# Random-feature attention and window attention in one kernel: VectorE's statistics and bias addition reordered, the denominators' constant added on ScalarE

## What was changed

- ScalarE adds the constant 1e-6 to the denominators (a_rd), behind the keys' exponential and ahead of the square of the next batch; VectorE did it before.
- On VectorE the bias addition (a_y) moves behind the xn2 operands, the first half of the statistics of xa (moments) moves ahead of the copies into kvb, and the second halves of all three statistics (merged) stand together at the end of the step, in the order a_y, xa, a_x1.
- SyncE issues the first loads of hs for the first window attention one step earlier, and those for the second ahead of the last step of the feed-forward network; TensorE gets a wait that keeps its first transposition of hs behind the use of the same bank.

```diff
+        def moments(src, st, st_sem):
+            for t in range(TPB):
+                nc.vector.bn_stats(st[:, t, :], src[:, t, :]).then_inc(st_sem, 1)
+
+        def merged(st, mv, mv_sem):
+            for t in range(TPB):
+                i = nc.vector.bn_aggr(mv[:, t, :], st[:, t, :])
+            i.then_inc(mv_sem, 1)
...
+            if on.behind:
+                act.wait_ge(A["o_ps"], n + 1)
+                until(act, A["rr"], n)
+                nc.scalar.activation(a_rd[:], bank[7][:, N:2 * N], ACT.Identity, bias=eps_a[:, 0:1]).then_inc(A["rd"], 1)
             if on.ahead:
                 act.wait_ge(A["qk_ps"], i + 2)
                 nc.scalar.activation(a_sq[:], bank[4][:], ACT.Square)
...
             if on.tail and part in (None, 0):
                 dve.wait_ge(A["o_ps"], k + 1)
-                nc.vector.tensor_scalar(a_rd[:], bank[7][:, N:2 * N], EPS_A, None, ALU.add).then_inc(A["rd"], 1)
-                dve.wait_ge(A["rd"], 2 * k + 1)
-                nc.vector.reciprocal(a_rr[:], a_rd[:]).then_inc(A["rd"], 1)
-                dve.wait_ge(A["rd"], 2 * k + 2)
+                dve.wait_ge(A["rd"], k + 1)
+                nc.vector.reciprocal(a_rr[:], a_rd[:]).then_inc(A["rr"], 1)
+                dve.wait_ge(A["rr"], k + 1)
...
-            if on.tail and part in (None, 1):
-                dve.wait_ge(A["w_ps"], k + 1)
-                if on.last:
-                    until(dve, A["yn"], l)
-                nc.vector.tensor_tensor(a_y[:, p], bank[7][:, 0:N].rearrange("p (t d) -> p t d", d=D),
-                                        bout[:].unsqueeze(1).broadcast_to([P, TPB, D]), ALU.add).then_inc(A["y"], 1)
+            if on.pre:
+                dve.wait_ge(A[f"x_in{1 - p}"], 16 * half_count(i + 3))
+                until(dve, A["rs"], i + 3)
+                moments(xa[:, 1 - p], a_st, A["st"])
...
+            if on.tail and part in (None, 1):
+                dve.wait_ge(A["w_ps"], k + 1)
+                if on.last:
+                    until(dve, A["yn"], l)
+                nc.vector.tensor_tensor(a_y[:, p], bank[7][:, 0:N].rearrange("p (t d) -> p t d", d=D),
+                                        bout[:].unsqueeze(1).broadcast_to([P, TPB, D]), ALU.add).then_inc(A["y"], 1)
...
-                stats(dve, a_y[:, p], a_st2, a_mv2, TPB, A["st2"], 2 * (k + 1), A["mv2"])
+                moments(a_y[:, p], a_st2, A["st2"])
...
-                stats(dve, a_x1[:, 1 - p], a_st3, a_mv3, TPB, A["st3"], 2 * (l + 1), A["mv3"])
+                moments(a_x1[:, 1 - p], a_st3, A["st3"])
             if on.pre:
-                dve.wait_ge(A[f"x_in{1 - p}"], 16 * half_count(i + 3))
-                until(dve, A["rs"], i + 3)
-                stats(dve, xa[:, 1 - p], a_st, a_mv, TPB, A["st"], 2 * (i + 4), A["mv"])
+                dve.wait_ge(A["st"], 2 * (i + 4))
+                until(dve, A["rs_xn"], i + 3)
+            if on.tail and part in (None, 1):
+                dve.wait_ge(A["st2"], 2 * (k + 1))
+                until(dve, A["yn"], k)
+            if on.last and part in (None, 2):
+                dve.wait_ge(A["st3"], 2 * (l + 1))
+            apart(dve)
+            if on.tail and part in (None, 1):
+                merged(a_st2, a_mv2, A["mv2"])
+            if on.pre:
+                merged(a_st, a_mv, A["mv"])
+            if on.last and part in (None, 2):
+                merged(a_st3, a_mv3, A["mv3"])
...
+                if X.l and isinstance(X.b, int) and X.b == 0:
+                    pe.wait_ge(G["u"], HC * M * X.l - 1)
                 nc.tensor.transpose(bank[5][:, 0:P], hs[:, X.p, X.t, :], ident[:]).then_inc(T["hT_ps"], 1)
...
             for i in range(M - 3, M):
+                if i == M - 1:
+                    ahead_of_last()
                 f_step(parts, i, i % 2 == 1)
...
+            def a_step(i, on, **k):
+                if isinstance(i, int) and i == B:
+                    sp.wait_ge(zero_out, 16 * 2 * L)
+                    t_sync(sp, 0, -1, 1)
+                    a_sync(sp, i, on, part=0, **k)
+                else:
+                    a_sync(sp, i, on, **k)
...
             for l in range(L):
-                t_sync(sp, l, -1, 1)
                 t_slots(sp, slot(l), seam(sp, l, a_end, f_end), behind(l))
                 for p in range(2):
                     sp.wait_ge(T[f"out{p}"], 8 * B * (l + 1))
-                f_steps(sp, parts(l))
+                f_steps(sp, parts(l), lambda: t_sync(sp, l + 1, -1, 1) if l + 1 < L else None)
...
-                if k in (2, 3):
-                    a_dve(dve, B + 2, A2, odd=False, part=k - 1)
+                if k in (2, 4):
+                    a_dve(dve, B + 2, A2, odd=False, part=k // 2)
```

More of the change, by code:

```diff
@@ L115, in build @@
         half_neg = sb("half_neg", [P, 16])
+        eps_a = sb("eps_a", [P, 1])
         tabs = sb("tabs", [P, 4, TPB, DH])
@@ L216, in setup_gpsimd @@
             nc.gpsimd.memset(half_neg[:], -0.5).then_inc(set_c, 1)
+            nc.gpsimd.memset(eps_a[:], EPS_A).then_inc(set_c, 1)
         def setup_vector(dve):
@@ L267, in setup_done @@
             eng.wait_ge(set_done, N_SET)
-            eng.wait_ge(set_c, 3)
+            eng.wait_ge(set_c, 4)
             eng.wait_ge(w_in, n_w[0])
@@ L439, in a_sync @@
             if on.load and not (isinstance(i, int) and i < -2):
-                until(sp, A["xn"], i + 3)
+                until(sp, A["rs_xn"], i + 3)
                 sp.dma_start(xa[:, p], x[bass.ds(i + 4, 1)].rearrange("b (t p) d -> p (b t) d", p=P)
@@ L667, in a_dve @@
                         j.then_inc(A["rs_xn"], 1)
-                dve.wait_ge(A["rs_xn"], i + 3)
-                dve.sem_inc(A["xn"], 1)
             if on.tail and part in (None, 1):
@@ L1356, in f_step, with f_steps @@
                     f(k, odd=odd ^ (d % 2 == 1))
-        def f_steps(eng, parts):
+        def f_steps(eng, parts, ahead_of_last=lambda: None):
             for i in range(0, 3):
@@ L1418, in _ @@
             setup_sync(sp)
-            steps(sp, lambda i, on, **k: a_sync(sp, i, on, part=0 if isinstance(i, int) and i == B else None, **k),
-                  lambda i: late_loads(sp, i))
-            sp.wait_ge(zero_out, 16 * 2 * L)
+            def a_step(i, on, **k):
[5 more added lines that the diff above has]
+                    a_sync(sp, i, on, **k)
+            steps(sp, a_step, lambda i: late_loads(sp, i))
             for l in range(L):
-                t_sync(sp, l, -1, 1)
                 t_slots(sp, slot(l), seam(sp, l, a_end, f_end), behind(l))
```

## The computation

```python
def _feature_map(x, rf):
    proj = jnp.einsum('bhnd,fd->bhnf', x, rf) / jnp.sqrt(jnp.float32(NUM_FEATURES))
    norm = jnp.linalg.norm(x, axis=-1, keepdims=True)
    return jnp.exp(proj - norm)
...
q_prime = _feature_map(q, random_features)
k_prime = _feature_map(k, random_features)
kv = jnp.einsum('bhnf,bhnd->bhfd', k_prime, v)
normalizer = jnp.einsum('bhnf,bhf->bhn', q_prime, k_prime.sum(axis=2))
out = jnp.einsum('bhnf,bhfd->bhnd', q_prime, kv)
out = out / (normalizer[..., None] + 1e-06)
out = jnp.transpose(out, (0, 2, 1, 3)).reshape(b, n, HIDDEN)
return jnp.einsum('bnh,oh->bno', out, w_out) + b_out
...
x = x + _layernorm(_L0_attn_ref(_layernorm(x, axis=-1), ...), axis=-1)
x = x + _layernorm(_L0_ffn_ref(_layernorm(x, axis=-1), ...), axis=-1)
```

## Baseline

| | before |
|---|---|
| median time of three runs | 1727.47 us |
| the profiled execution's own time | 1729.26 us |
| span of its profile | 1727.4 us |
| TensorE busy | 1630.0 us, 94% |
| VectorE busy | 1467.0 us, 85% |
| ScalarE busy | 1297.0 us, 75% |
| GpSimd busy | 1156.3 us, 67% |
| granted TensorE clock, mean | 0.988 of full speed |

### Profiler output for the unedited kernel

The page is one execution under the profiler, slowest core; times in us unless marked ns, Lnnn a source line. Parts: engine busy times, 40 slices in busy tenths (PEclk is TensorE's granted clock), DMA queues, the critical chain, the costliest instruction groups (busy, mean ns, idle before and its releaser), DMA issues. The chain is left out here.

```text
span 1727.4 us, 53965 instructions
## 1 busy us (share of the span) xinstructions
PE 1630.0 (94%) x17733; PEld 1111.9 (64%) x17861; DVE 1467.0 (85%) x3284; ACT 1297.0 (75%) x3588; POOL 1156.3 (67%) x1143
## 2 busy tenths in 40 slices
PE   6999999779999999999989998999999999998997
PEld 3555555547777776777756655777777776776664
DVE  4888888878999999999967758999998998996996
ACT  5888889748888989998962226898998899895221
POOL 2677677668777777777752226777777777774664
PEclk9999999989999999999999999999999999999999
DMA  3221111111111111111123321111111111113442
GB/s 117 64 58 49 54 55 49 52 33 42 43 46 33 43 43 36 43 39 39 41 65 95 93 66 29 45 40 39 43 34 42 46 33 43 45 32 86 116 122 85
DMA packets 201098, 94.04 MB, mean 54 GB/s; under 512 B 82579, under 2 KB 192061, under 8 KB 201021
## 3 DMA queue, kind: packets, MB, share of 16 engines
q1 hardware_dynamic: 201020, 93.06, 20.4%
HBM read 51.00 MB, written 25.23 MB: 44 GB/s over the span
## 5 line engine op out<-in xcount | busy, mean ns | idle before, releaser
L878 ACT ACTIVATE pr<-banks,nb,rr 128x128 f32<-128x128 f32 x1024 | 455.5, 464 | 7.5 <-DVE nb L947 7.5
L779 POOL TENSOR_TENSOR rr<-ss,half_neg 128x16 f32<-128x16 f32 x128 | 374.2, 2923 | 19.1 <-POOL ss L776 17.0
L796 POOL TENSOR_TENSOR pr<-pr,rl 128x512 f32<-128x512 f32 x256 | 266.1, 1040 | 102.3 <-DVE rl L909 102.3
L917 DVE TENSOR_REDUCE ss<-sq 128x16 f32<-128x1024 f32 x128 | 156.1, 1219 | 78.2 <-ACT sq L827 64.8
L1248 ACT ACTIVATE f_g<-banks,b_s 128x512 f32<-128x512 f32 (+1 forms) x96 | 65.8, 686 | 201.6 <-PE banks L1332 191.4
L878 ACT ACTIVATION_READ_ACCUMULATOR pr<-banks,nb,rr 128x1 f32 x1024 | 216.2, 211 | 0.0
L925 DVE TENSOR_REDUCE mx<-banks 128x8 f32<-128x1024 f32 x128 | 155.9, 1218 | 9.0 <-PE banks L1054 8.1
L787 POOL TENSOR_TENSOR krot<-ka,rr 128x512 f32<-128x512 f32 x128 | 134.6, 1052 | 22.3 <-POOL rr L779 11.6
L869 ACT COPY pT<-banks 128x512 f32<-128x512 f32 x128 | 75.0, 586 | 96.1 <-PE banks L1006 96.1
L1006 PE MATMUL banks<-ident,pr 128*128 128x128 f32 x1024 | 141.3, 281 | 5.9 <-POOL pr L796 5.9
L1054 PE MATMUL banks<-kT,qT 64*64 64x128 f32 x2048 | 140.3, 277 | 0.0
(11 more groups left out here) (125 smaller groups left out, 4222.7 us busy)
## 6 DMA issues: line engine op xcount, KB each, us to landing
ve<-vt SPq DMA_DIRECT2D x128, 128.0 KB, 2.2
hs<-y_d SPq DMA_DIRECT2D x128, 64.0 KB, 2.0
yt<-y_d SPq DMA_DIRECT2D x64, 128.0 KB, 2.1
y_d<-yn SPq DMA_DIRECT2D x64, 128.0 KB, 2.0
f_h<-y_d SPq DMA_DIRECT2D x128, 64.0 KB, 2.0
f_y<-y_d SPq DMA_DIRECT2D x64, 128.0 KB, 2.2
xa<-in_L_attn_x SPq DMA_DIRECT2D x32, 128.0 KB, 2.2
xr<-in_L_attn_x SPq DMA_DIRECT2D x32, 128.0 KB, 2.4
```

The lines of the kernel that those rows point to most:

```text
L779: nc.gpsimd.tensor_tensor(rr[:, r, :], ss[:, r, :], half_neg[:], ALU.pow).then_inc(T["rr"], 1)
L796: nc.gpsimd.tensor_tensor(pr[:, e], pr[:, e], rl[:, e].unsqueeze(2).broadcast_to([P, UH, P]), ALU.mult).then_inc(T[("ne", "no")[e]], 1)
L878: a = nc.scalar.activation(pr[:, e, j, :], bank[e][:, j * P:(j + 1) * P], ACT.Exp, bias=nb[:, X.t, UH * e + j:UH * e + j + 1], scale=rr[:, ...
L917: nc.vector.tensor_reduce(ss[:, 2 * X.p + X.t, :], sq[:].rearrange("p (h d) -> p h d", d=DH), AX.X, ALU.add).then_inc(T["ss"], 1)
```

## Measured

Run time stayed within half a per cent, down by 0.33%.

The changed kernel takes 1720.75 us (median of 16 runs, 1717.37 to 1725.87), the kernel before 1727.18 us in the same comparisons (1724.45 to 1729.23). The ratio is 0.9967, with a 95% interval of 0.9959 to 0.9974: faster by 4.5 to 7.1 us. The gain is just under half of the 13 us that was forecast. The runs of the changed kernel lie 8.5 us apart, those of before 4.8 us.

A forecast was written before the change was run, and what follows sets the result against it. The prediction held that no engine is quite full in the first stage and a loop through ScalarE, VectorE and TensorE sets the step; 1727.5 - 6 (first stage) - 7 (seams) = 1714.5 us, range 1706 to 1723.

The forecast's parts named there:

- 6 us from the first stage: First stage, 32 batches at about 10 us: net gain of 0.2 us per step, about 6 us over the stage.
- 7 us from the seams: Two seams into the window attention: earlier hs loads remove both TensorE pauses and, with a faster restart, gain 7 us.
- both pauses of TensorE for hs: Seams into the window attention: TensorE stood still 2.73 and 2.65 us until hs landed; both pauses should go.
- The faster restart: TensorE behind the two seam pauses: restarts faster once they go, counted within the 7 us for both seams.
- the net 0.2 us per step in the first stage: First-stage loop: about 0.4 us gained on VectorE less 0.2 us lost on ScalarE per step.
- 1.2 us between the end of qkm and its use: GpSimd, first stage: masked copies end at 160.82, 1.2 us before needed; gathering the statistics' last steps uses most of that.
- The rival named in the forecast: First stage: later residual and inverse roots push qkm past the root, steps grow 0.4 us, total 1733 us; slower given 0.06.
- The 0.4 us themselves: VectorE, first stage: ready when the root is, instead of 0.47 us late, gaining about 0.4 us per step.
- ScalarE's addition: ScalarE, between the keys' and queries' exponential: a similar copy takes 0.42 us, 0.12 us was free; 0.2 us loss counted.

## Looking back

### Why the prediction was half right

The forecast was 1714.5 us, as 6 us from the first stage and 7 us from the seams; 1720.75 us was measured. The direction and the range held, the size did not: of the two terms, the first-stage one failed.

- **The main cause of the gain is the earlier loads of hs at the two seams.** Put into the kernel before with nothing else changed, they gave 1721.3 us against 1726.2, a ratio of 0.9964, and the whole change has 0.9967. The forecast said that both pauses of TensorE for hs, the input of the window attention (2.73 and 2.65 us), would go and the restart be faster, 7 us in all. The pauses went. The second seam gave 4.5 us in the traces, of which about 1 us is a first projection in 1.12 us instead of 2.08. By the ratio the two seams are worth 6.2 us (4.1 to 8.5), so this term was sized well. The faster restart is not there in every execution: of three traces with the old loads two show the slow first projection (2.08 and 2.07 us) and one does not (1.12), and the second seam took 11.35, 12.56 and 9.79 us in them, with the early loads 6.9.
- **The step that failed is the net 0.2 us per step in the first stage, 6 us in all.** The change without the earlier loads took 1726.96 us against 1726.2, ratio 1.0001 (0.9992 to 1.0009), and the steady step went from 9.94 to 9.93 us. VectorE did become free for the key operand before ScalarE's square root was done, as forecast; then it waited for qkm, GpSimd's masked copies.
- **Why nothing came of it:** the forecast saw 1.2 us between the end of qkm and its use, and expected the gathered second halves of the statistics to use most of it. But that use was VectorE's late start, which the change was to remove; to the end of the root there were only 161.59 - 160.82 = 0.77 us. GpSimd's inverse roots, which stand ahead of qkm, moved 1.0 to 1.1 us back, from 3.76 us behind the key operand's start to 4.75 or 4.85. A new loop over GpSimd closed: bias, normalisation, residual, statistics, three inverse roots of 1.0 us, qkm, key operand, together 9.97 us in the step that starts at 156.22. So the key operand started only 0.15 us earlier in the step, and it ran 0.13 us longer, as GpSimd's normalisation a_yo now ran beside it. With the third inverse root moved behind qkm the step fell to 9.74 us and the time to 1716.88 us, ratio 0.9945 (0.9931 to 0.9959). The rival named in the forecast, qkm pushed past the root, thus came true by 0.16 or 0.07 us in alternate steps, but the step did not grow by the 0.4 us that it named.
- **The 0.4 us themselves were too many.** Even with qkm out of the way and VectorE 0.03 us behind the root, the step gained 0.20 us. The forecast counted VectorE's whole lateness in one step, 0.47 us (0.28 in every other one). Much of it cost nothing, since TensorE put a projection of 1.10 us between the root and the keys' features, which began 1.17 to 1.28 us behind the root before the change and 1.18 us behind it in this run. That this run gained the 0.2 us per step that was forecast is luck: 0.4 us of gain and 0.2 us of cost were both too large.
- **ScalarE's addition was charged 0.2 us per step, and cost 0.03.** The instruction takes 0.47 us, but the root starts 6.73 us behind the keys' exponential instead of 6.70. ScalarE still waited 0.7 to 0.8 us per step for the keys' features, and even with the inverse root moved 0.6 us. The Trainium skill (ScalarE: Activation LUTs, Table sets: the hidden batching unit) says that cheap functions such as identity are in every table set; the trace agrees: the square follows 0.37 us after the addition's start, with no table load between them.
- **One cost was not forecast at all:** with the statistics of xa, the first stage's input, ahead of the key operand, a late load of xa stops the whole loop. In the profiled execution VectorE waited 3.31 us for it behind the second layer's weights, TensorE's granted clock in that stretch fell to 0.89, and two steps took 24.27 us instead of 20.54. With the load issued ahead of the weights the two steps took 20.54 us, but the time was 1719.15 us, 2.4 us less by the ratios with intervals that overlap. What the late load costs in the median thus stays open.
- **And one gain was not forecast:** VectorE's wait of 2.79 us for GpSimd's a_yo in the first slots of the window attention went when the last statistics moved by one slot. Alone this measured 0.9993 (0.9985 to 1.0002), so its worth in time stays open; in the traces the first slots became 1.7 and 1.9 us shorter by it in the two kernels that have it with the old order.
- **And at the first seam the new order took back part of what the loads gave.** With the loads alone this seam was 3.2 us shorter in the trace (14.40 us instead of 17.63), with the full change 1.4 us (16.22): TensorE then waited 1.37 us for the bias, which in the new order stands behind other work of VectorE, and its next product took 3.43 us instead of 1.93.

Also open are a drift of about 1.3 us between the first and the second window attention and one of 1.1 us behind the second seam, in code that the change does not touch.

### What to carry to other kernels

Freeing one engine in a loop of several is worth only the room to the next loop: follow the new order all the way round, through the slow small steps of the other engines too, before pricing it, and measure the room to the time at which the change wants the result, not to the time at which it was used before. When an instruction moves ahead of critical work, its waits move with it; look at what stands before its load in the issuing queue, in the first steps as well as the steady ones. At the seam between stages, a load that waits behind unrelated transfers costs its pause and often a slow restart, and moving it is cheap.

### What was unexpected of the hardware

GpSimd's normalisation a_yo and VectorE's key operand xn2 slowed each other. Before, they overlapped for 0.3 to 0.5 us: a_yo took 800 ns and xn2 748 ns in the mean. After, they run at the same time in each steady step. The costliest groups by form, from 100 to 300 us, of the kernel after:

```profile
L494 POOL TENSOR_SCALAR a_yo<-a_x,a_mv,a_rs 128x128 f32<-128x128 f32 x40 | 43.2, 1086 | 0.0
L664 DVE SCALAR_TENSOR_TENSOR xn<-nrm,hones,qkm 128x512 f32<-128x512 f32 x40 | 31.0, 814 | 15.8 <-ACT nrm L511 15.8
```

Two of each per step make xn2 0.13 us longer on the loop. The Trainium skill (SBUF — State Buffer, SBUF: two separate sides) says that GpSimd and a VectorE instruction with two SBUF inputs share one pair of ports, and that one of them blocks while the other holds it. The trace agrees in that both grow, xn2 by 9% and a_yo by 36%, and in that the one that starts first keeps its time: in the step at 166 us a_yo begins at 166.09 and takes its 0.80 us, and xn2 begins at 166.19 and takes 0.88. It does not show a block for the whole instruction, as xn2 would then have ended some 0.7 us later and not 0.13. With the third inverse root behind qkm xn2 began first (155.08 against 155.30); it took its 1.42 us for the pair, and the pair of a_yo 2.68 instead of 1.59.

Issuing a transfer on SyncE is not free either: single loads of weights took 0.34 to 0.55 us each, the pair of biases at 67.66 even 2.26 us, and 5.9 us of them stood in front of xa.
